# A graph layer over 16 graphs: head, first rounds and tail rearranged, transfers halved in number

## The edit

- `AHEAD, OWN = (0, 1), (2, 3)` takes the place of `LATE`: from round 2 on, chunks 2 and 3 of at are transposed and split at the start of their own round, and chunks 0 and 1 of the next graph late in the round. Round 1 makes all four in its own round. The order of the other splits on ScalarE and GpSimd moves with it; a chunk of a is rounded up to two rounds ahead (`split_a(g + 2, 1)`).
- Loads of a, x and bias, and stores, go in two transfers (even and odd partitions of the tile) instead of four; the semaphore values follow. `a_hi_done` becomes one semaphore per chunk.
- The loads of graph 0 are begun by SyncE and ScalarE, half each. So are half of the a of graph 1 and half of the last stores.
- Round 0: TensorE first runs two products on a zeroed tile, then z, then the transposes of x; the transposes of at come ahead of the constants on VectorE; the sums come behind the x relations; x of graph 1 is transposed ahead of `finish(0)`. The constants for the x relations now go to a bank of their own, `rel_ps[3]`.

```diff
--- before.py
+++ after.py
@@ -28,7 +28,7 @@
 FIRST_SPLIT = 1
 
 
-LATE = (1, 2, 3, 4)
+AHEAD, OWN = (0, 1), (2, 3)
 
 
 ON_SYNC, ON_SCALAR = (0, 1), (2, 3)
@@ -45,10 +45,12 @@
     assert FEAT == P and OUT == P and NODES == 512
 
 
-    x_d = x.rearrange("g (h k e) f -> g k h e f", k=C, e=2)
-    adj_d = adj.rearrange("g (h k e) m -> g k h e m", k=C, e=2)
-    out_d = out.rearrange("g (h k e) f -> g k h e f", k=C, e=2)
-    bias_d = b.rearrange("(h k e) o -> k h e o", k=C, e=2)
+    x_d = x.rearrange("g (h k e) f -> g e h k f", k=C, e=2)
+    adj_d = adj.rearrange("g (h k e) m -> g e h k m", k=C, e=2)
+    out_d = out.rearrange("g (h k e) f -> g e h k f", k=C, e=2)
+    bias_d = b.rearrange("(h k e) o -> e h k o", k=C, e=2)
+    adj_chunks_d = adj.rearrange("g (h k e) m -> g k h e m", k=C, e=2)
+    out_chunks_d = out.rearrange("g (h k e) f -> g k h e f", k=C, e=2)
 
     blocks_d = adj.rearrange("g (i r) (q m) -> g q r i m", r=Q, q=4)
...
@@ -184,12 +188,13 @@
         def maxima(g, q):
             return (NR - 1) * g + q
 
-        def loads(g, slots):
-            return 4 * 16 * (g // slots + 1)
+        def loads(g, slots, transfers):
+            return transfers * 16 * (g // slots + 1)
 
         def a_loads(g):
 
-            return loads(g, 3) - (64 if g % 3 == 0 else 0)
+            return loads(g, 3, 2) - (32 if g % 3 == 0 else 0)
+
 
         def after(eng, s, value):
             if value > 0:
@@ -207,40 +212,42 @@
 
         @block.sync
         def _(sp):
-            def load_a(g):
-                after(sp, a_hi_done, C * (g - 2))
+            def load_a(g, halves=(0, 1)):
+                for s in a_hi_done:
+                    after(sp, s, g - 2)
                 after(sp, a_lo_done, len(SPLIT_Z) * (g - 3))
                 after(sp, z_mm, g - 2)
-                for j in range(C):
-                    sp.dma_start(a[g % 3][:, j, :], adj_d[g][j]).then_inc(a_in[g % 3] if g else a0_in[j], 16)
+                for e in halves:
+                    sp.dma_start(a[g % 3][e:P:2], adj_d[g][e]).then_inc(a_in[g % 3], 16)
 
             def load_blocks(g):
                 after(sp, at_tr, C * (g - 2))
                 for q in ON_SYNC:
                     sp.dma_start(blocks[g % 3][q * Q:(q + 1) * Q], blocks_d[g][q]).then_inc(blocks_in[g % 3], 16)
 
-            def load_x(g):
+            def load_x(g, halves=(0, 1)):
                 after(sp, x_lo_done, g - 4)
                 after(sp, xt_tr, g - 3)
                 after(sp, xb_done, g - 3)
                 after(sp, y_mm, g - 3)
-                for k in range(C):
-                    sp.dma_start(xs[g % 4][:, k, :], x_d[g][k]).then_inc(x_in[g % 4], 16)
+                for e in halves:
+                    sp.dma_start(xs[g % 4][e:P:2], x_d[g][e]).then_inc(x_in[g % 4], 16)
 
             def store(g):
                 sp.wait_ge(o_done, C * (g + 1))
-                for k in range(C):
-                    sp.dma_start(out_d[g][k], o[g % 2][:, k, :]).then_inc(stored[g % 2], 16)
-
-            load_x(0)
-            load_a(0)
+                for e in range(2):
+                    sp.dma_start(out_d[g][e], o[g % 2][e:P:2]).then_inc(stored[g % 2], 16)
+
+            load_x(0, (0,))
+            for j in (0, 2):
+                sp.dma_start(a[0][:, j, :], adj_chunks_d[0][j]).then_inc(a0_in[j], 16)
             load_blocks(0)
             sp.dma_start(w[:], W[:, 0:FEAT, :].rearrange("r f o -> f r o")).then_inc(w_in, 16)
             load_x(1)
-            load_a(1)
+            load_a(1, (0,))
             load_blocks(1)
-            for k in range(C):
-                sp.dma_start(bias[:, k, :], bias_d[k]).then_inc(bias_in, 16)
+            for e in range(2):
+                sp.dma_start(bias[e:P:2], bias_d[e]).then_inc(bias_in, 16)
             load_x(2)
             load_a(2)
             load_blocks(2)
@@ -252,12 +259,12 @@
                 if g > 0:
                     store(g - 1)
 
-            for done, before, chunks in ((o_last_done, 0, LAST_ON_VECTOR), (o_done, C * (GRAPHS - 1), LAST_ON_SCALAR)):
-                for n, j in enumerate(chunks):
-                    sp.wait_ge(done, before + n + 1)
-                    sp.dma_start(out_d[GRAPHS - 1][j], o[1][:, j, :]).then_inc(stored[1], 16)
-            for s in stored:
-                sp.wait_ge(s, 64 * (GRAPHS // 2))
+            for n, j in enumerate(LAST_ON_VECTOR):
+                sp.wait_ge(o_last_done, n + 1)
+                sp.dma_start(out_chunks_d[GRAPHS - 1][j], o[1][:, j, :]).then_inc(stored_last, 16)
+            sp.wait_ge(stored[0], 32 * (GRAPHS // 2))
+            sp.wait_ge(stored[1], 32 * (GRAPHS // 2 - 1))
+            sp.wait_ge(stored_last, 64)
 
         @block.scalar
         def _(act):
@@ -269,13 +276,12 @@
             def split_a(g, j):
                 if g == 0:
                     act.wait_ge(a0_in[j], 16)
-                elif j == 0:
+                else:
                     act.wait_ge(a_in[g % 3], a_loads(g))
-                if j == 0:
                     after(act, z_mm, g - 1)
                     after(act, parts_done, 2 * (g - 1))
                 act.activation(a_hi[g % 2][:, j, :], a[g % 3][:, j, :], ACT.Copy,
-                               accum_out=sums[g % 2][:, j:j + 1]).then_inc(a_hi_done, 1)
+                               accum_out=sums[g % 2][:, j:j + 1]).then_inc(a_hi_done[j], 1)
 
             def split_at(g, k):
...
@@ -320,77 +326,80 @@
                 after(act, max_done, maxima(g, 0))
                 if g == 0:
                     act.wait_ge(c_done, 2)
+                    act.wait_ge(warm_done, 1)
                 act.activation(best[:], rel_ps[0][:], ACT.Identity, bias=c_col[:, 0:1]).then_inc(first_done, 1)
 
             def normalize(g, chunks=range(C)):
                 act.wait_ge(shift_done, g + 1)
-                after(act, stored[g % 2], 64 * (g // 2))
+                after(act, stored[g % 2], 32 * (g // 2))
                 for j in chunks:
                     act.activation(o[g % 2][:, j, :], t[:, j, :], ACT.Identity, bias=shift[:, j:j + 1],
                                    scale=rstd[:, j:j + 1]).then_inc(o_done, 1)
 
+            act.dma_start(xs[0][1:P:2], x_d[0][1]).then_inc(x_in[0], 16)
+            for j in (1, 3):
+                act.dma_start(a[0][:, j, :], adj_chunks_d[0][j]).then_inc(a0_in[j], 16)
             load_blocks(0)
-            split_xt(0)
             for j in range(C):
                 split_a(0, j)
+            act.dma_start(a[1][1:P:2], adj_d[1][1]).then_inc(a_in[1], 16)
+            load_blocks(1)
+            split_xt(0)
             split_z(0)
-            load_blocks(1)
+            split_at(0, 0)
+            split_at(0, 1)
             act.wait_ge(w_in, 16)
             act.activation(w_hi[:], w[:], ACT.Copy).then_inc(w_hi_done, 1)
-            for k in range(C):
-                split_at(0, k)
+            split_at(0, 2)
+            split_at(0, 3)
+            split_y(0)
+            start_max(0)
+            spread_sums(0, range(C))
             load_blocks(2)
-            split_y(0)
-            spread_sums(0, range(C))
-            start_max(0)
             load_blocks(3)
-            for j in range(C):
-                split_a(1, j)
+            split_a(1, 1)
             round_x(1)
+            split_a(1, 2)
+            split_a(1, 3)
             split_xt(1)
+            split_a(1, 0)
 
             for g in range(1, GRAPHS):
                 more = g + 1 < GRAPHS
-                early = more and g + 1 not in LATE
-                if g in LATE:
-                    for k in range(C):
-                        split_at(g, k)
-                if early:
-                    for j in range(C):
-                        split_a(g + 1, j)
+                for k in OWN if g > 1 else range(C):
+                    split_at(g, k)
                 split_z(g)
                 if more:
                     split_xt(g + 1)
-                if early:
+                    if g == 1:
+                        split_a(g + 1, 1)
+                    split_a(g + 1, 2)
                     round_x(g + 1)
-                    split_at(g + 1, 0)
-                elif more:
-                    split_a(g + 1, 0)
                 spread_sums(g, (0, 1))
                 start_max(g)
                 spread_sums(g, (2, 3))
-                if early:
-                    split_at(g + 1, 1)
-                    split_at(g + 1, 2)
-                elif more:
-                    split_a(g + 1, 1)
-                    round_x(g + 1)
                 if g + 3 < GRAPHS:
                     load_blocks(g + 3)
+                if more:
+                    split_a(g + 1, 3)
                 split_y(g)
-                if early:
-                    split_at(g + 1, 3)
-                elif more:
-                    split_a(g + 1, 2)
-                    split_a(g + 1, 3)
+                if more:
+                    for k in AHEAD:
+                        split_at(g + 1, k)
```

(85 more changed lines are left out.)

## The computation

```python
A_fwd  = [adj, adj, shifted]              # shifted = eye rolled by one row
A_list = A_fwd + [swapaxes(a, 1, 2) for a in A_fwd] + [eye]     # 7 relations
HW  = einsum('bnf,rfo->rbno', x, W[:, :128]) + einsum('rd,rdo->ro', W_edges, W[:, 128:])[:, None, None, :]
AHW = einsum('rbnm,rbmo->rbno', A, HW)
y   = max(AHW, axis=0) + b
out = layernorm(x + y, axis=-1)
```

## Where the time went without the edit

| what | value |
|---|---|
| time, median of 3 runs | 238.3 us |
| the profiled execution's own time | 238.22 us |
| its span | 236.4 us |
| TensorE (PE) busy | 210.3 us, 89% |
| VectorE (DVE) busy | 172.9 us, 73% |
| ScalarE (ACT) busy | 167.9 us, 71% |
| GpSimd (POOL) busy | 164.9 us, 70% |
| moved by DMA | 43.17 MB, mean 183 GB/s |
| chain that ended last | PE 67%, POOL 12%, issue 8%, ACT 5%, DVE 3%, DMA 2% |

### One profiled run, no edit

How to read it: one execution, slowest core, us unless ns; L and a number is a source line. 1 busy time by engine, 2 the same in 40 slices (tenths; PEclk the granted TensorE clock), 3 DMA queues, 4 the chain that set the end, 5 groups by cost and what they waited for, 6 DMA issues and landing times.

```text
span 236.4 us, 3751 instructions
## 1 busy us (share of the span) xinstructions
PE 210.3 (89%) x889; PEld 146.0 (62%) x889; DVE 172.9 (73%) x372; ACT 167.9 (71%) x463; POOL 164.9 (70%) x225
## 2 busy tenths in 40 slices
PE   0678898999898699999999999999999999999930
PEld 0344666676575376767767676767676767676720
DVE  1345468867679569797979798887979797975761
ACT  2447368594968977988888888879797979781601
POOL 3001848959776996979788897979797979794211
PEclk9999799999999799999999999999999999999995
DMA  7999999999498795989789696979796950101011
GB/s 168 271 293 252 262 277 258 300 237 258 112 237 168 211 170 131 237 178 260 161 245 203 206 236 197 191 218 222 205 237 177 244 101 1 44 0 47 0 44 44
DMA packets 63077, 43.17 MB, mean 183 GB/s; under 512 B 4240, under 2 KB 54800, under 8 KB 63056
## 3 DMA queue, kind: packets, MB, share of 16 engines
q1 hardware_dynamic: 46032, 34.29, 59.0%
q10 hardware_dynamic: 16896, 8.39, 17.8%
q0 software_dynamic: 128, 0.26, 0.5%
HBM read 38.73 MB, written 4.19 MB: 182 GB/s over the span
## 4 chain that ended last, share of the span: by engine, by line
PE 67%; POOL 12%; issue 8%; ACT 5%; DVE 3%; DMA 2%; SPq 1%; ACTq 0%; POOLq 0%; DVEq 0%
PE rel_ps L624 10%; PE y_ps L645 10%; PE rel_ps L626 8%; PE rel_ps L625 8%; PE z_ps L638 4%; POOL a_lo L519 4%; PE z_ps L625 3%; PE z_ps L626 3%; PE z_ps L624 3%; POOL at_lo L525 3%; PE rel_ps L670 2%; PE y_ps L624 2%; PE back_ps L614 2%; PE y_ps L625 2%; PE xt_ps L607 2%
## 5 line engine op out<-in xcount | busy, mean ns | idle before, releaser
L519 POOL TENSOR_TENSOR a_lo<-a,a_hi 128x512 fp32r<-128x512 f32 x45 | 57.9, 1290 | 3.6 <-ACT a_hi L277 3.3
L285 ACT ACTIVATE at_hi<-at 128x512 fp32r<-128x512 f32 x64 | 39.8, 626 | 2.5 <-DVE at L397 2.5
L397 DVE STREAM_TRANSPOSE at<-blocks 128x512 f32<-128x512 f32 x64 | 40.0, 683 | 0.0
L277 ACT ACTIVATE a_hi<-a 128x512 fp32r<-128x512 f32 x64 | 39.5, 624 | 0.0
L525 POOL TENSOR_TENSOR at_lo<-at,at_hi 128x512 fp32r<-128x512 f32 x30 | 38.3, 1297 | 0.0
L424 DVE TENSOR_TENSOR best<-rel_ps,best 128x512 f32<-128x512 f32 x48 | 33.2, 692 | 6.8 <-PE rel_ps L626 3.5
L329 ACT ACTIVATE o<-t,shift,rstd 128x128 f32<-128x128 f32 x62 | 25.5, 483 | 14.4 <-POOL shift L570 14.4
L645 PE MATMUL y_ps<-at,xs 128*128 128x512 f32 x68 | 31.9, 594 | 1.4 <-DVE at L397 1.4
L421 DVE SCALAR_TENSOR_TENSOR best<-rel_ps,c_col,best 128x512 f32<-128x512 f32 x32 | 24.0, 750 | 7.5 <-ACT best L323 5.0
L531 POOL TENSOR_TENSOR x_lo<-xs,x_hi 128x384 fp32r<-128x384 f32 x15 | 15.1, 1005 | 16.3 <-ACT x_hi L296 16.3
L315 ACT ACTIVATE sum_rows<-z_ps,masks 128x128 fp32r<-128x128 f32 x64 | 20.7, 388 | 8.0 <-PE z_ps L620 7.8
(11 more groups left out here) (79 smaller groups left out, 484.6 us busy)
## 6 DMA issues: line engine op xcount, KB each, us to landing
a<-in_adj_dram SPq DMA_DIRECT2D x64, 256.0 KB, 4.3
blocks<-in_adj_dram ACTq DMA_DIRECT2D x32, 256.0 KB, 7.9
blocks<-in_adj_dram SPq DMA_DIRECT2D x32, 256.0 KB, 6.8
xs<-in_x_dram SPq DMA_DIRECT2D x64, 64.0 KB, 7.0
out_dram<-o SPq DMA_DIRECT2D x64, 64.0 KB, 2.5
w<-in_w_dram SPq DMA_DIRECT2D x1, 448.0 KB, 7.6
bias<-in_b_dram SPq DMA_DIRECT2D x4, 64.0 KB, 7.4
tables<-in_tables_dram POOLq DMA_DIRECT2D x1, 194.5 KB, 4.9
```

The costliest lines, as they stand in the source:

```text
L277: act.activation(a_hi[g % 2][:, j, :], a[g % 3][:, j, :], ACT.Copy, accum_out=sums[g % 2][:, j:j + 1]).then_inc(a_hi_done, 1)
L285: act.activation(at_hi[g % 2][:, k, :], at[g % 2][:, k, :], ACT.Copy, accum_out=sums[g % 2][:, C + k:C + k + 1]).then_inc(at_hi_done, 1)
L397: dve.transpose(at[g % 2][:, k, :], blocks[g % 3][:].rearrange("p i (h k e) -> p k i h e", k=C, e=2)[:, k]).then_inc(at_tr, 1)
L519: pool.tensor_tensor(a_lo[g % 2][:, SPLIT_Z.index(j), :], a[g % 3][:, j, :], a_hi[g % 2][:, j, :].bitcast(F32), ALU.subtract).then_inc(a_l ...
```

## Timing with the edit

Faster: a run takes 3.7% less time than it did.

After the change the kernel takes 229.88 us (median of 4 runs), against 237.88 us for the kernel before, measured alongside. Some executions of a kernel come out a few per cent longer at a lower granted clock (here one of 235.82 us), and ratios and comparisons go by the others, here 227.32, 229.42 and 230.33 us. The ratio is 0.963, 95% interval 0.9527 to 0.9732: 8 to 9 us faster. The profiled execution took 227.32 us with a span of 225.5 us; it is the fastest of the runs, so its trace shows 10.9 us less span where the medians differ by 8.0 us.

The account below looks back on a forecast made before the run. TensorE was taken to set the pace once settled, at 12.50 us a round. From 238.3 us, 6.5 (rounds), 4 (head) and 1 (tail) were taken off: 226.8, say 227 us, 8 in 10 between 223 and 233.

Parts of the forecast that it names:

- The main cause: Rounds 1 to 4: spreading the work on at evenly, two chunks ahead and two in their own round, takes back 6.5 of 8.75 us.
- The round that did both: Fourth round, 16.90 us: ScalarE and GpSimd make at for their own round and a whole round ahead; TensorE's clock falls to 0.90.
- Round 1: First round after the head: keeps all four chunks of at and should stay near 13.8 us, later rounds near 12.6.
- The step that failed: the head: Before round 1: warm-up products, two load queues and reordering bring round 1 forward 4 us; then GpSimd's a_lo of graph 1 binds.
- The tail: End of the kernel: four stores issued in 2.48 us by one queue; two queues save about 1 us.
- Halving the transfers: Settled rounds: half the number of transfers changes nothing on the path, as TensorE is full there.
- The danger named on the other side: Own-round chain transpose, at_hi, at_lo, sums exposed every round, 1.4 us each: 15 us against 12 gained, about 241 us; slower: 0.03.

## Review

### Why the prediction was right, and where its head was wrong

Below, z(0) and y(0) are the products z and y of graph 0, and the whole chunk of z, multiplied in float32 at the end of z, marks where each round stands. "The trace" is that of one profiled execution: 236.4 us of span before, 225.5 us after.

**The main cause.** The kernel is faster because rounds 1 to 4 now take the 12.5 us in which TensorE is full, instead of 14.4, 14.0, 13.6 and 16.6 us. In the traces the stretch from round 1 to round 15 fell by 8.2 of the 10.9 us. With the new order of the rounds alone the kernel took 231.34 against 238.24 us (ratio 0.973, interval 0.965 to 0.980); with everything new but that order it took 236.9 against 237.85 us (ratio 0.997, interval 0.992 to 1.002). The prediction named this cause and put it at 6.5 us; it measured 6.9 us alone in time and 8.2 us in the trace of the full change. About half of the 8.2 us, 4.0 us, lies in the fourth round.

**Why those rounds were long.** The prediction gave all of it to where the chunks of at (the transposed adjacency) are made, in their own round or a round ahead. For the first three rounds that is half of it. The timeline of GpSimd in round 3 of the kernel before, with its idle gaps:

```profile
62.40 0.20 POOL L540 TENSOR_TENSOR sums_hi<-sums,zeros 128x8 fp32r<-128x8 f32 x1 [1.50 <-issue]
...
66.85 1.28 POOL L519 TENSOR_TENSOR a_lo<-a,a_hi 128x512 fp32r<-128x512 f32 x1 [1.24 <-ACT a_hi L277]
...
71.98 1.28 POOL L519 TENSOR_TENSOR a_lo<-a,a_hi 128x512 fp32r<-128x512 f32 x1
```

of ScalarE, which ends the last at_hi there:

```profile
62.08 0.18 ACT L285 ACTIVATION_READ_ACCUMULATOR at_hi<-at 128x1 f32 x1
```

and of TensorE, which needs the last a_lo:

```profile
73.32 0.50 PE L624 MATMUL z_ps<-a_hi,x_hi 128*128 128x512 f32 x1 [0.81 <-POOL a_lo L519]
```

After the change, round 3 on GpSimd:

```profile
54.75 1.28 POOL L530 TENSOR_TENSOR a_lo<-a,a_hi 128x512 fp32r<-128x512 f32 x1 [0.82 <-ACT a_hi L283]
56.83 0.20 POOL L552 TENSOR_TENSOR sums_hi<-sums,zeros 128x8 fp32r<-128x8 f32 x1 [0.79 <-ACT at_hi L291]
...
62.61 2.55 POOL L530 TENSOR_TENSOR a_lo<-a,a_hi 128x512 fp32r<-128x512 f32 x2
```

GpSimd is busy about 10.7 us in a round either way. Before, it idled 1.5 us ahead of the sums (the last at_hi ended at 62.26 us) and 1.24 us more for the first a_hi it needed of the next graph, and it ended its last a_lo at 73.26 us, just as TensorE stood waiting for it. Now the first a_lo of the next graph, whose a_hi ScalarE makes at the end of the round before, fills a part of the gap ahead of the sums, and only two chunks of at are waited for. With the new order of the splits, but all four chunks of at in their own round, rounds took 13.1 us; with the old order put back into the new kernel, rounds 1 to 3 took 13.6 to 13.7 us. So the order of the splits is worth 0.5 to 0.6 us a round, and the half made ahead 0.6 us. That it is these gaps of GpSimd which the order closes is read from the traces; no run changed GpSimd's order alone.

**The round that did both.** Round 4 of before, 16.6 us by its products, was read rightly: there ScalarE made eight chunks of at and four of a, and zt_hi came late. TensorE stood 2.23 us for zt_lo, which is made from it:

```profile
79.97 0.30 PE L620 MATMUL z_ps<-tables,sum_parts 128*128 128x128 f32 x1 [2.23 <-DVE zt_lo L407]
...
80.47 0.63 PE L625 MATMUL rel_ps<-xt_lo,w_hi 128*128 128x512 f32 x1
80.90 0.63 PE L626 MATMUL rel_ps<-xt_hi,w_lo 128*128 128x512 f32 x1
```

Behind that idle time nine matmuls of 512 columns took 3.7 us instead of 2.1 us, 0.43 us apart instead of 0.23 us, at a granted clock of 0.50 from 81 to 83 us: the lower of its two levels (1.2 against 2.4 GHz). By the Trainium skill, page "TensorE: Matmul & The Clock Gate", Part 1, the lower clock is the idle state, and activity releases it; this trace agrees with the fall behind the idle 2.23 us. The even spread has no such round. The rounds of the kernel before that make all four chunks a round ahead take 12.5 us as well; a kernel that does so from the start of the rounds was not run, so it isn't shown that two and two is better than that.

**Round 1.** Expected to stay near 13.8 us because it still makes four chunks itself; it measured 12.5 us. With the old head it was 13.69 us, with the new head and the old rounds 13.62 us, so it takes both. A likely part of the head in it is that x of graph 1 is transposed ahead of the last relations of round 0, so that ScalarE and VectorE have that split behind them and start on at sooner: with the old head ScalarE waited 4.5 us for that transposed x. No run moved this transpose alone. The term of 6.5 us for the rounds was smaller than the trace's 8.2 us by 1.7 us, and round 1 is 1.3 us of that.

**The step that failed: the head.** It was to bring round 1 forward by 4 us, up to the point where GpSimd's a_lo of graph 1 binds. In the profiled execution TensorE was through with round 0 4.0 us sooner, but GpSimd bound already well before that: round 1 started 2.95 us sooner, and at its whole chunk of z 1.80 us were left. With the rounds of before put back, 0.24 us was left there in the trace, and the time was not clear of that before. What the runs showed:

- The 4.0 us at the end of round 0 are not those of an earlier start alone. Before the change TensorE stood 1.89 us ahead of the last relations of round 0, and twelve products of 512 columns took 4.4 us, most of them at a granted clock of 0.50; after it they took 2.9 us.
- GpSimd got its work late. ScalarE starts blocks of graphs 2 and 3 right ahead of a_hi of graph 1, and the last two starts took 1.9 us instead of the 0.9 to 1.2 us of two starts in the settled part of that trace, with ScalarE standing idle. So its first a_hi of graph 1 began at 23.91 us, 1.2 us later than before the change (22.75 us); a_lo and x_lo followed, and round 1 waited for them. With the starts behind the splits a_hi began 2.95 us sooner and the whole chunk of z in round 1 came 2.9 us sooner, 1.1 us of it because y(0) had come sooner in that run; but the two rounds after it grew by 1.7 us, one of them by a 0.91 us wait for x. In rounds 1 and 2 the DMA engines move 270 to 290 GB/s, against about 210 GB/s later, and what the head gains can be lost in the loads there.
- The two products on zeros bought nothing that a trace shows. Where z(0) began at 5.8 and 6.0 us its passes were fast from the third on, but then z(0) stood for its third chunk of a in both. Where it began at 7.0 us, with TensorE's weight loads idle for 3.3 us ahead of it, and at 7.9 and 8.7 us, it began at the slow spacing of 0.85 us all the same. Without the products the kernel took 228.07 us, inside the 227.3 to 230.3 us with them.
- z(0) starts when its data comes, and that moves by itself: at 5.82, 5.88, 6.04, 7.00 and 8.65 us in five kernels whose first loads are the same, against 8.62 and 8.89 us in two with the old ones. The whole chunk of z in round 1 came at 30.34, 31.06, 31.88 and 31.90 us in four kernels with the new head (31.06 us without the products on zeros), and at 32.14 and 32.71 us with the old one. So the head is worth between a few tenths and 2.4 us, not 4, and the 1.80 us of the compared pair are partly luck.

**The tail.** The last four stores are started by two queues instead of one. Put at 1 us, this measured 0.9 us in the trace.

**Halving the transfers.** Said to change nothing in settled rounds, and so it was: with four transfers per tile again the rounds still took 12.5 us, and its comparable times, 228.5 and 230.97 us, show no difference. What it does for the head is open: the whole chunk of z in round 1 came 3.8 us later in that one trace.

**The sum.** 226.8 us was forecast; 229.88 us was measured, inside the range of 223 to 233 us. In the traces the three terms came to 8.2, 1.8 and 0.9 us, 10.9 us in sum, where 11.5 us had been forecast: the rounds gave more than was put on them, the head 2.2 us less, and two errors cancelled in part, which is luck. The medians differ by only 8.0 us, as the profiled execution was the fastest. The danger named on the other side, that the chain inside a round would be exposed in every one, did not come; with all four chunks in their own round it does, at 0.6 us a round and not 1.4 us.

### What to carry to other kernels

Where a few early rounds are longer than settled ones though TensorE's work is the same, look at the gaps of the engine that delivers last, not only at its busy time: GpSimd was busy 10.7 of 13.9 us, and two gaps of 1.5 and 1.2 us made up nearly all the rest. Fill such a gap with work of the next round that is ready, and avoid switching from all-late to all-ahead in the middle, which costs one round that does both (16.6 against 12.5 us here); half in the own round and half ahead needs no such round. Put the start of a transfer that isn't urgent behind the urgent work of the engine that starts it; here that brought the next round 1.9 us sooner, of which the two rounds behind it lost most again. Price a rearranged head at what is left at the first product that waits for the slowest helper, not at where its first instruction moves.

### What was not expected of the hardware

- Starting a transfer can hold up the engine that starts it. ScalarE's two starts of 256 KB block loads took 0.83 us at 21.0 us (0.32 and 0.51 us) and the next two 1.93 us right behind them; 3.23 us in another kernel. All that time ScalarE computed nothing (idle 1.73 and 3.03 us). It is what stands behind the start in the program that waits: with the splits put ahead, a single start took 2.58 us while ScalarE did its splits, and it idled 0.72 us.
- In the head the granted clock reads 1.00 from 0 to 24 us before the change, though passes of 512 columns lie 0.85 us apart at first and 0.43 us later. The spacing tells there what the record of the clock doesn't. With the old rounds put back, the record does show it: 0.58 from 9 to 12 us, over passes 0.85 us apart.
- The same loads let z(0) start at 5.8 to 8.7 us from one kernel to the next, though nothing ahead of it was changed but the products on zeros in one of the five kernels; where it started at 7.0 us and not at 5.8 us, the fast passes were gone as well.
- TensorE's clock fell behind idle times that look short: 1.89 us ahead of the last relations of round 0, then a granted clock of 0.50 from 26 to 29 us; 2.23 us in round 4, then 0.50 from 81 to 83 us.
